# A graph network kernel: the first messages moved beside the sort of the list, one more source block kept back, and nine dense blocks moved from the last part to the first

## The chip, the cores and the metric

The kernel runs on one core of one Trainium2 chip. The metric is device time in microseconds of one launch. Five engines work side by side on their own instruction streams: TensorE (PE in the rows, PEld for its weight loads), VectorE (DVE), ScalarE (ACT), GpSimd (POOL) and SyncE (SP). Each takes its stream strictly in the order in which it was written, and they meet in semaphores only.

## What is computed

Nodes have 32 features, 100,000 of them; there are 25,000 edges, sorted by `dst`. Four graph layers follow one another, each ended by a layer norm over the features:

```python
x = LN(x + sum over edges with src=n of (relu([x[dst], ea16] @ W1 + b1) @ W2 + b2))        # L0
x = LN(x + attention of 4 heads: softmax over a node's edges of leaky(a_src + a_dst))      # L1
x = LN(x + (sum over edges of x[src]*w, summed at dst-of-rows) @ W)                        # L2
out = LN(x + GINE layer: relu(mlp((1+eps)*x + sum of relu(x[src] + ea32))))                # L3
```

A node that no edge touches passes through the same norms and the last layer's two matrices with nothing added. The kernel computes that for all nodes (the dense blocks, written straight to `out`) and computes the nodes with edges on edge rows, whose results it scatters over `out` at the end.

## The kernel before

**Layout.** 25,088 edge rows lie as 128 partitions (4 column groups of 32 features) by J = 6272 columns, cut into NB = 7 blocks of W = 896 columns. `S` holds rows of source nodes, `D` rows of destination nodes, `T1` and `T2` are work areas of the same size. PSUM is in two lanes (`ps[0]`, `ps[1]`); small results and the transposes of the sort use `pi`, which is `ps[1][1]`.

**Stages, in order of time.**
1. VectorE sorts (a bitonic network; TensorE turns the 128x128 tiles in `net_turn`, L986 and following, twice per level above 8): sources, positions, destinations; then `net_join` (L1025, L1539) finds which rows meet, and `net_sort(2, 16)` sorts the resulting list. GpSimd meanwhile gathers: `x` by `dst`, `attN` rows by edge (7 blocks, `ga`), then `x_src(range(EARLY))`, rows of `x` by source for the first EARLY = 4 blocks. ScalarE takes each gathered `attN` block apart (L778 to 784).
2. After the list is back from DRAM and its indices are set (`idx_rdy` 2), the first messages: per block b, TensorE turns 14 tiles (`edge_turns`), ScalarE copies them out (`edge_in`), TensorE multiplies (`edge_mlp`: 4 products of 896 columns, then 2 after ScalarE's two relus), VectorE adds the bias (L1736) and scans (L1643, a running sum). Blocks alternate between the lanes.
3. `forward_end`, the rows to `table`, and GpSimd's `updates(0)` (gather from `table`, scatter to `upd`). Beside it: `totals`, the layer norms of the first EARLY source blocks (`act_ln`, L672 to 677, and `ln_out`), then dense blocks 0 to 5 (`dense_end(0)`).
4. Norms of the destination rows (they read `upd`), the score, the remaining source blocks one by one (`turn_src` and `local` on lane 1; their rows come from `x_src(range(EARLY, NB))`, which GpSimd issues after `updates(0)`), the attention, `updates(1)` beside dense blocks 6 to 11, `updates(2)`.
5. Last part: dense blocks 12 to 48 (`dense_some(2, FILL[b])`) with seven steps `from4` between (L1850 adds gathered `row8` rows, TensorE turns them, ScalarE copies, VectorE scans). FILL says how many dense steps stand ahead of each. GpSimd gathers `row8` into two buffers: block b >= 2 may start only when VectorE's additions of block b-2 are done.
6. When the last dense block has landed in `out`, GpSimd scatters 196 tiles of source rows (`put(0)`), then 196 of destination rows (`put(1)`).

A dense block is 512 columns and 10 steps (`D_STEPS`), three in flight on three lanes (`DL`). `dense_order(a, e)` writes the interleaved order, and all engines follow the same one. `STEPS` counts what each kind of step adds to the lanes' semaphores of TensorE, ScalarE and VectorE.

Of the kernel before, what the change touches and what calls it, by code (L numbers as in the profile page):

```python
# [61 lines left out]
ND = -(-DJ // DW)  # L62
EARLY = 4
STAGES = SUB // 2 * HEADS
# [9 lines left out]
    "turn_in": (1, 1, 0, 0, 0), "ln_rows": (2, 3, 1, 1, 0), "rows_out": (1, 1, 0, 0, 1), "ln": (2, 3, 1, 0, 0),  # L74
    "mlp": (2, 1, 1, 0, 0), "edge": (5, 4, 1, 0, 0), "score": (1, 1, 0, 0, 0), "score_src": (1, 0, 0, 0, 0), "attend": (8, 0, 5, 0, 0),
    "scale": (1, 1, 1, 0, 0), "to_row4": (2, 1, 1, 0, 0), "from_row4": (2, 2, 2, 0, 0), "final": (1, 3, 2, 0, 0),
# [6 lines left out]

DENSE = ((0, 6), (6, 12), (12, ND))

# [11 lines left out]

FILL = (100, 42, 42, 42, 42, 42, 42)

# [8 lines left out]
def count_steps():  # L108
# [8 lines left out]
    for L in range(3):  # L117
        if L == 1:
            for b in range(SUB):
                step(b % 2, "attend", "msg", 1, b)  # L120
        elif L == 0:
            for b in range(NB):
                step(b % 2, "edge", "msg", 0, b)
        before["sums", L] = Count(*now[1])
# [38 lines left out]
def build(nc, x, src, dst, ea16, ea32, ew, w1a, b1a, w2a, b2a, watt, fcw, fcb, batt, wz, wzt, eps, wg, bg, out):  # L163
    ctx = ExitStack()
    with ctx:
# [119 lines left out]
        turn_rdy, turned = sem("turn_ready"), sem("turned")  # L285
        small_rdy, small_mm = sem("small_ready"), sem("small_mm")
        dchain = sem("dve_chain")
        srt_rdy = sem("sorted_ready")
# [33 lines left out]
        def blk(t, b, w=W):  # L322
            return t[:, b * w:(b + 1) * w]
# [326 lines left out]
        def _(act):  # L650
# [157 lines left out]

            def edge_in(b):

                l, n = b % 2, before["msg", 0, b]
                wait_pe(l, n.pe + 1)
                copy(l, blk(D, b), ps[l][1][:, 0:W])
                wait_pe(l, n.pe + 2)
                copy(l, AB[l][0:64, :], ps[l][0][0:64, 0:W])

            edge_in(0)
            for b in range(NB):
                if b + 1 < NB:
                    edge_in(b + 1)  # L820
                l, n = b % 2, before["msg", 0, b]
                act_relu(l, n.pe + 3, HB[l][:, :], 1, b1a_c)
                act_relu(l, n.pe + 4, X3[l][:, :], 0, b1a_c)
            for b in range(NB):
# [50 lines left out]
        def _(pe):  # L875
# [117 lines left out]

            def net_sort(h, top):
                cur, other = va, vb
                for k in range(1, top + 1):
# [3 lines left out]
                    if k > 8:  # L1000
                        net_turn(cur, h * SC)
                        cur, other = (other, cur) if n1 % 2 == 0 else (cur, other)
                        net_turn(cur, h * SC)
                        cur, other = other, cur
                    elif k % 2:
                        cur, other = other, cur
# [19 lines left out]
            def net_join():  # L1026
# [15 lines left out]
                r.then_inc(small_mm, 1)  # L1042

            pe.wait_ge(consts, N_CONST)
            net_sort(1, 15)
# [10 lines left out]
            net_join()  # L1056
            net_sort(2, 16)
            index_tiles((t0, t2), True)
# [28 lines left out]

            def edge_turns(b):

                l, n = b % 2, before["msg", 0, b]  # L1090
                begin(l, n)
                pe.wait_ge(d_rows, b + 1)
                turn_tiles(l, 1, lambda k: D[:, b * W + k * P:b * W + (k + 1) * P])
                turn_tiles(l, 0, lambda k: a16[:, (b * KB + k) * 64:(b * KB + k + 1) * 64], 64)

            def edge_mlp(b):

                l, n = b % 2, before["msg", 0, b]
                pe.wait_ge(act_n[l], n.act + 2)
                for g in range(2):  # L1100
                    o = ps[l][1 - g]
                    mm(o, wA[:, g, :], blk(D, b), stop=False)
                    mm(o, wE[:, g, :], AB[l][0:64, :], start=False).then_inc(pe_n[l], 1)
                pe.wait_ge(act_n[l], n.act + 3)
                pe.wait_ge(act_n[l], n.act + 4)
                mm(ps[l][1], wB[:, 0, :], HB[l][:, :], stop=False)
                mm(ps[l][1], wB[:, 1, :], X3[l][:, :], start=False).then_inc(pe_n[l], 1)

            def table_rows(L, t, w):
# [18 lines left out]

            cen = center[:, :]
            edge_turns(0)  # L1130
            for b in range(NB):
                if b + 1 < NB:
                    edge_turns(b + 1)
                edge_mlp(b)
            table_rows(0, T1, cen)
# [103 lines left out]
        def _(dve):  # L1239
# [286 lines left out]
            link(v.tensor_copy(srt[1], r[:, 0:SC]))  # L1526
            dve.sem_inc(srt_rdy, 1)
            def net_join(tab, query, i, loads):

# [91 lines left out]
            def carries(end, prod, largest):  # L1621

                for i in range(C - 1):
# [12 lines left out]
                    dve.sem_inc(cr_used, 1)  # L1636

            def scan_block(o, i, mask, b, back, w=W):

                d = slice(None, None, -1) if back else slice(None)  # L1640
                first = b == (NB - 1 if back else 0)
                at = (b + 1) * w if back else b * w - 1
                link(v.tensor_tensor_scan(blk(o, b, w)[:, d], blk(mask, b, w)[:, d], blk(i, b, w)[:, d],  # L1643
                                          0.0 if first else o[:, at:at + 1], ALU.mult, ALU.add))

# [86 lines left out]

            for b in range(NB):
                l, n = b % 2, before["msg", 0, b]
# [154 lines left out]
```

## Time and profile before

| | |
|---|---|
| median of 3 runs | 2438.6 us (2428.32 to 2439.34) |
| the profiled execution | 2441.1 us, its span 2439.1 us |
| busy: TensorE, VectorE, ScalarE, GpSimd | 970.3, 1249.8, 502.6, 1487.9 us |
| chain that ended last | VectorE 28%, TensorE 25%, GpSimd 23%, issue 13%, ScalarE 7%, DMA 3% |

No engine is busy throughout, so totals say little: the stages must be read one by one. A row of a timeline or of the chain begins with the start in us from the span's start and the duration; in square brackets stands how long the engine had been idle and what ended that.

### The profile page before, as it was taken

How to read it: one execution, taken by the hardware profiler on the slowest of the kernel's cores; microseconds unless marked ns; L12 is line 12 of the kernel's file. 1: busy time of each engine (PE TensorE's matmuls, PEld its weight loads, DVE VectorE, ACT ScalarE, POOL GpSimd, SP SyncE). 2: the span in 40 equal slices, each digit the busy share in tenths (PEclk: the TensorE clock that was granted, in tenths of full speed). 3: DMA queues.
4: the chain of work that ended last, by engine and by line, in shares of the span. 5: the costliest groups of instructions: out<-in, count | busy, mean ns of one | idle time of the engine just before them, and what ended most of it. 6: DMA issues, size and time to landing. Idle time of an engine off the chain costs nothing.

```text
span 2439.1 us, 13494 instructions
## 1 busy us (share of the span) xinstructions
PE 970.3 (40%) x3694; PEld 568.5 (23%) x3694; DVE 1249.8 (51%) x2407; ACT 502.6 (21%) x881; POOL 1487.9 (61%) x1462
## 2 busy tenths in 40 slices
PE   0101011013863575385566566276666266300000
PEld 0000000012341342133234344144444133100000
DVE  8777978875265512467332723777877712100000
ACT  0100000001221431002443132166655122100000
POOL 7777677777727675004730376706773577777777
PEclk9999999999986897597787689688988678655555
DMA  3741122221010220001110143213332000000000
GB/s 99 281 131 47 37 48 48 40 41 25 12 61 17 58 65 10 20 0 58 41 60 23 58 88 80 66 60 92 116 100 70 19 12 11 12 11 11 11 11 11
DMA packets 129349, 125.61 MB, mean 51 GB/s; under 512 B 79501, under 2 KB 99601, under 8 KB 129017
## 3 DMA queue, kind: packets, MB, share of 16 engines
q0 software_dynamic: 46208, 37.50, 7.7%
q1 hardware_dynamic: 43746, 58.29, 7.2%
q10 hardware_dynamic: 39312, 28.91, 3.9%
q8 instruction: 29, 0.48, 0.1%
q14 instruction: 54, 0.43, 0.1%
HBM read 59.44 MB, written 65.95 MB: 51 GB/s over the span
## 4 chain that ended last, share of the span: by engine, by line
DVE 28%; PE 25%; POOL 23%; issue 13%; ACT 7%; DMA 3%; POOLq 1%; DVEq 0%; ACTq 0%; SPq 0%
POOL out L559 16%; PE ps L879 11%; DVE rest L1374 7%; DVE rest L1375 5%; POOL work L554 4%; POOL upd L559 3%; ACT big L708 3%; PE ps L991 2%; DVE big L1643 2%; PE ps L950 2%; PE ps L945 2%; PE ps L942 2%; PE ps L951 1%; DVE rest L1369 1%; DVE rest L1396 1%
## 5 line engine op out<-in xcount | busy, mean ns | idle before, releaser
L554 POOL DMA_INDIRECT work<-table,from x132 | 146.0, 1106 | 367.8 <-issue 204.2
L559 POOL DMA_INDIRECT out<-rest,src_end x196 | 202.5, 1033 | 115.6 <-issue 62.1
L549 POOL DMA_INDIRECT big<-in_x,src_id x196 | 199.0, 1015 | 68.4 <-issue 68.4
L549 POOL DMA_INDIRECT big<-attN,edge_id x196 | 194.2, 991 | 72.1 <-issue 61.2
L991 PE MATMUL ps<-ident,rest 128*128 128x128 f32 x160 | 50.3, 442 | 465.8 <-DVEq L1367 464.1
L549 POOL DMA_INDIRECT big<-in_x,big x200 | 195.3, 977 | 61.7 <-issue 61.7
L559 POOL DMA_INDIRECT out<-big,dst_end x196 | 192.5, 982 | 66.1 <-issue 64.7
L549 POOL DMA_INDIRECT big<-row,src_row x112 | 117.8, 1052 | 124.7 <-DVE work L1850 76.4
L1612 DVE SCALAR_TENSOR_TENSOR big<-ps,cols,work 128x896 f32<-128x896 f32 x42 | 48.3, 1151 | 261.0 <-ACT work L677 261.0
L1374 DVE TENSOR_TENSOR rest<-rest 128x128 f32<-128x128 f32 (+1 forms) x510 | 171.4, 336 | 17.6
L1375 DVE TENSOR_TENSOR rest<-rest 128x128 f32<-128x128 f32 (+1 forms) x510 | 165.9, 325 | 0.0
L1334 DVE TENSOR_REDUCE inverse<-big 128x16 f32<-128x512 f32 x147 | 100.3, 686 | 87.1 <-ACT big L708 82.5
L991 PEld LDWEIGHTS ps<-ident,rest 128*128 128x128 f32 x160 | 25.6, 209 | 489.5 <-DVEq L1367 406.4
L879 PE MATMUL ps<-big,center 128*128 128x512 f32 x224 | 111.4, 638 | 32.8 <-DVE big L1830 18.2
L559 POOL DMA_INDIRECT upd<-work,home x88 | 96.4, 1096 | 26.8 <-issue 26.8
L549 POOL DMA_INDIRECT work<-row,src_row x84 | 95.2, 1133 | 28.4 <-issue 25.3
L950 PE MATMUL ps<-center,big 128*128 128x128 f32 x392 | 92.4, 322 | 35.4 <-ACT big L708 35.4
L879 PE MATMUL ps<-work,mean 128*128 128x512 f32 (+1 forms) x168 | 78.5, 592 | 52.5 <-ACT work L672 52.5
L782 ACT ACTIVATE big<-big 128x448 f32<-128x448 f32 x7 | 4.2, 598 | 450.3 <-DMA big<-attN,edge_id 450.3
L950 PEld LDWEIGHTS ps<-center,big 128*128 128x128 f32 x392 | 70.1, 224 | 80.1 <-ACT big L708 80.1
L672 ACT ACTIVATE work<-ps,cols 128x896 f32<-128x896 f32 x42 | 42.2, 1005 | 218.5 <-PE ps L879 155.4
L951 PE MATMUL ps<-center,big 128*128 128x128 f32 x392 | 86.7, 308 | 0.0
(318 smaller groups left out, 2536.7 us busy)
## 6 DMA issues: line engine op xcount, KB each, us to landing
row<-work SPq DMA_DIRECT2D x7, 1792.0 KB
big<-in_x ACTq DMA_DIRECT2D x49, 256.0 KB, 3.0
out<-big ACTq DMA_DIRECT2D x49, 256.0 KB, 2.2
table<-work SPq DMA_DIRECT2D x21, 448.0 KB, 2.5
attN<-big SPq DMA_DIRECT2D x8, 988.8 KB
work<-upd SPq DMA_DIRECT2D x14, 448.0 KB, 3.5
row<-big SPq DMA_DIRECT2D x7, 896.0 KB, 7.8
big<-in_x,big POOLq DMA_INDIRECT x200, 3.7
```

The source lines that it names most:

```text
L549: nc.gpsimd.indirect_dma_start(out=o, out_offset=None, in_=t, in_offset=bass.IndirectOffsetOnAxis(ap=index[:, m:m + 1], axis=0)).then_inc( ...
L554: nc.gpsimd.indirect_dma_start(out=o, out_offset=None, in_=t, in_offset=bass.IndirectOffsetOnAxis(ap=index[:, m:m + 1], axis=0), bounds_ch ...
L559: nc.gpsimd.indirect_dma_start(out=t, out_offset=bass.IndirectOffsetOnAxis(ap=index[:, m:m + 1], axis=0), in_=i, in_offset=None, bounds_ch ...
L708: nc.scalar.activation(o, i_, f, **k).then_inc(dact[l], 1)
L879: r = nc.tensor.matmul(o[:, a:e], w, i[:, a:e], start=start, stop=stop)
L942: r = nc.tensor.matmul(q, wX[:, 0, :], X, start=True, stop=True)
L950: nc.tensor.matmul(o, X[:, k * P:(k + 1) * P], center[:, :], start=True, stop=False)
L951: r = nc.tensor.matmul(o, A[:, k * P:(k + 1) * P], center[:, :], start=False, stop=True)
L991: r = nc.tensor.transpose(pi[:, a:a + P], t[:, a:a + P], ident[:, :])
L1334: go(v.tensor_reduce(s_, by_row(H), AXX, ALU.add))
L1374: v.tensor_tensor(b[:, :, 0, :], a[:, :, 0, :], a[:, :, 1, :], ALU.min)
L1375: link(v.tensor_tensor(b[:, :, 1, :], a[:, :, 0, :], a[:, :, 1, :], ALU.max))
```

## The change

- The steps of stage 2 are split (`edge_turns`, `edge_hidden`, `edge_out`) and moved ahead. Blocks 0 to 3 (AHEAD = 4), on both lanes, go between `net_join`'s last small product and `net_sort(2, 16)`; VectorE tells by the new semaphore `joined` that the join no longer needs `pi`. Blocks 4 to 6 use lane 0 alone (`edge_lane`) and stand between the turns of the levels 9 to 16 (`edges_beside`).
- The bias is added by ScalarE instead of VectorE (STEPS "edge": 5, 5, 0). VectorE keeps the scans: blocks 0 and 1 after the sort, where it waits for the list, the other five where the message stage was.
- ScalarE takes four `attN` blocks apart, then does the four message blocks, then the rest in turn.
- EARLY is 3 instead of 4.
- Dense blocks are split 15, 6, 28 instead of 6, 6, 37, and FILL is (10, 10, 30, 50, 50, 50, 50) instead of (100, 42, ...).

```diff
-EARLY = 4
+EARLY = 3
+AHEAD = 4
-    "edge": (5, 4, 1, 0, 0)
+    "edge": (5, 5, 0, 0, 0)
-DENSE = ((0, 6), (6, 12), (12, ND))
+DENSE = ((0, 15), (15, 21), (21, ND))
-FILL = (100, 42, 42, 42, 42, 42, 42)
+FILL = (10, 10, 30, 50, 50, 50, 50)
+def edge_lane(b):
+    return b % 2 if b < AHEAD else 0
 # ScalarE
+            for b in range(AHEAD):
+                rows_apart(b)
             act.wait_ge(ready, 2)
+            edge_in(0)
+            for b in range(AHEAD):
+                if b + 1 < AHEAD:
+                    edge_in(b + 1)
+                edge_hidden(b)
+                edge_out(b)
+            rows_apart(AHEAD)
+            for b in range(AHEAD, NB):
+                edge_in(b)
+                edge_hidden(b)
+                if b + 1 < NB:
+                    rows_apart(b + 1)
+                edge_out(b)
 # TensorE
+            def edges_beside(k):
+                turn = {9: AHEAD, 12: AHEAD + 1, 14: AHEAD + 2}
+                hidden = {10: AHEAD, 13: AHEAD + 1, 15: AHEAD + 2}
+                last = {11: AHEAD, 14: AHEAD + 1, 16: AHEAD + 2}
+                if k in last:
+                    edge_out(last[k])
+                if k in turn:
+                    edge_turns(turn[k])
+                if k in hidden:
+                    edge_hidden(hidden[k])
             net_join()
-            net_sort(2, 16)
+            pe.wait_ge(joined, 1)
+            edge_turns(0)
+            for b in range(AHEAD):
+                if b + 1 < AHEAD:
+                    edge_turns(b + 1)
+                edge_hidden(b)
+                edge_out(b)
+            begin(1, before["sums", 0])
+            net_sort(2, 16, edges_beside)
 # VectorE
                 small_mms()
                 link(v.tensor_copy(rm_c, pi[:, 512:514]))
+                dve.sem_inc(joined, 1)
...
                 dve.sem_inc(srt_rdy, 1)
+                for b in range(2):
+                    edge_sums(b)
                 dve.wait_ge(nb_in, 16 * loads)
...
-            for b in range(NB):
-                l, n = b % 2, before["msg", 0, b]
-                dve.wait_ge(pe_n[l], n.pe + 5)
-                one(v.tensor_scalar(blk(T1, b), ps[l][1][:, 0:W], b2a_c, None, ALU.add), l)
-                dve.wait_ge(dve_n[l], n.dve + 1)
-                scan_block(T1, T1, NS, b, False)
+            for b in range(2, NB):
+                edge_sums(b)
```

## Rows read from the trace of the kernel before

**Rows 1.** The page, part 4: shares of the chain that ended last, by engine.

```profile
DVE 28%; PE 25%; POOL 23%; issue 13%; ACT 7%; DMA 3%; POOLq 1%; DVEq 0%; ACTq 0%; SPq 0%
```

**Rows 2.** Stretches: busy (instructions) of PE, PEld, DVE, ACT, POOL; clock, DMA, GB/s.

```profile
589.00:695.00 106.00, 86.70 (x266) 42.96 (x266) 23.05 (x17) 26.31 (x28) 68.70 (x66) 0.96 0.08 15
...
1572.00:1911.20 339.20, 222.06 (x992) 139.46 (x992) 251.40 (x363) 196.96 (x458) 162.62 (x149) 0.86 0.28 84
```

**Rows 3.** Chain in order of time, first messages: start, us, what.

```profile
589.71 5.78 PE ps L891 x28
...
595.49 6.62 PE ps L879 x16
...
603.28 3.25 PE ps L879 x8
...
607.82 1.72 PE ps L891 x14
...
609.54 6.62 PE ps L879 x16
```

**Rows 4.** Timeline of ACT: the copy ending block 3's taking apart.

```profile
419.76 0.96 ACT L784 ACTIVATE big<-big 128x896 f32<-128x896 f32 x1
```

**Rows 5.** Timeline of DVE: join's end, list back, first operation behind the scans.

```profile
407.35 0.16 DVE L1564 COPY cols<-ps 128x2 f32<-128x2 f32 x1 [1.16 <-PE ps L1041]
...
585.16 0.29 DVE L1283 TENSOR_SCALAR rest<-rest 98x256 int32<-98x256 int32 x1 [3.81 <-DMA rest<-list]
...
694.90 0.15 DVE L1625 COPY cols<-big 128x1 f32<-128x1 f32 x1
```

**Rows 6.** Timeline of PE: turns inside the sort of the list.

```profile
465.04 1.11 PE L991 MATMUL ps<-ident,rest 128*128 128x128 f32 x4 [57.73 <-DVEq L1367]
...
489.49 1.11 PE L991 MATMUL ps<-ident,rest 128*128 128x128 f32 x4 [7.99 <-DVEq L1367]
```

**Rows 7.** Line 942 by stretches: PE busy (x), PEld busy (x), clock, DMA, GB/s.

```profile
1575.00:1600.00 25.00, 4.15 (x4) 1.00 (x4) 0.50 0.18 50
...
1616.90:1652.05 35.15, 5.63 (x10) 1.49 (x10) 1.00 0.23 75
```

**Rows 8.** Line 1643: durations in ns min/median/max, first and last start.

```profile
L1643 DVE TENSOR_TENSOR_SCAN big<-not_start,big x29: 1791/2083/2085, 607.7 to 1887.3; 128x896 f32<-128x896 uint8 x21, 128x784 f32<-128x784 uint8 x8
```

**Rows 9.** Groups of POOL, 528.4 to 677.6: busy us, mean, idle before.

```profile
L549 POOL DMA_INDIRECT big<-in_x,src_id x112 | 115.2, 1029 | 34.1 <-issue 34.1
```

**Rows 10.** Timeline of POOL: the first gather of the first updates.

```profile
718.19 1.01 POOL L554 DMA_INDIRECT work<-table,from  x1 [40.68 <-SPq L498]
```

**Rows 11.** Timeline of ACT, 770:860: early norms, two dense stores, next norm.

```profile
772.31 1.01 ACT L672 ACTIVATE work<-ps,cols 128x896 f32<-128x896 f32 x1 [1.02 <-PE ps L879]
...
778.18 1.01 ACT L672 ACTIVATE work<-ps,cols 128x896 f32<-128x896 f32 x1 [1.02 <-PE ps L879]
...
818.29 0.35 ACTq L698 DMA_DIRECT2D out<-big  x1
...
825.32 0.35 ACTq L698 DMA_DIRECT2D out<-big  x1
...
857.51 1.01 ACT L672 ACTIVATE work<-ps,cols 128x896 f32<-128x896 f32 x1 [7.28 <-PE ps L907]
```

**Rows 12.** Chain in order of time: two late source blocks begin.

```profile
937.71 3.26 PE ps L879 x8
...
952.69 5.26 PE ps L879 x8
```

**Rows 13.** Line 1850, additions of `from4` from the first buffer: columns as above.

```profile
L1850 DVE TENSOR_TENSOR work<-big x8: 1081/1084/1086, 1657.5 to 1884.6; 128x896 f32<-128x896 f32 x8
```

**Rows 14.** Timeline of POOL: first gather of block 2, last of block 6; first scatter.

```profile
1659.81 0.94 POOL L549 DMA_INDIRECT big<-row,src_row  x1 [76.44 <-DVE work L1850]
...
1856.53 1.16 POOL L549 DMA_INDIRECT big<-row,src_row  x1 [0.30 <-issue]
...
1911.25 1.32 POOL L559 DMA_INDIRECT out<-rest,src_end  x1 [53.55 <-DMA out<-big]
```

More of the change, by code:

```diff
@@ L74 @@
     "turn_in": (1, 1, 0, 0, 0), "ln_rows": (2, 3, 1, 1, 0), "rows_out": (1, 1, 0, 0, 1), "ln": (2, 3, 1, 0, 0),
-    "mlp": (2, 1, 1, 0, 0), "edge": (5, 4, 1, 0, 0), "score": (1, 1, 0, 0, 0), "score_src": (1, 0, 0, 0, 0), "attend": (8, 0, 5, 0, 0),
+    "mlp": (2, 1, 1, 0, 0), "edge": (5, 5, 0, 0, 0), "score": (1, 1, 0, 0, 0), "score_src": (1, 0, 0, 0, 0), "attend": (8, 0, 5, 0, 0),
     "scale": (1, 1, 1, 0, 0), "to_row4": (2, 1, 1, 0, 0), "from_row4": (2, 2, 2, 0, 0), "final": (1, 3, 2, 0, 0),
@@ L122, in count_steps @@
             for b in range(NB):
-                step(b % 2, "edge", "msg", 0, b)
+                step(edge_lane(b), "edge", "msg", 0, b)
         before["sums", L] = Count(*now[1])
@@ L286, in build @@
         small_rdy, small_mm = sem("small_ready"), sem("small_mm")
+        joined = sem("join_read")
         dchain = sem("dve_chain")
@@ L775, in dense_end, with rows_apart @@
                     act.wait_ge(dst_[l], 16 * dense_blocks(l, e))
-            for b in range(NB):
+            def rows_apart(b):
                 act.wait_ge(ga[b % 2], 16 * C * KB * (uses(b) + 1))
@@ L784, in _, with edge_in, edge_hidden, edge_out @@
                 nc.scalar.activation(blk(D, b).rearrange("p (m f) -> p m f", f=F), rows[:, :, XD:XD + F], ACT.Copy).then_inc(d_rows, 1)
-            act.wait_ge(ready, 2)
+            def edge_in(b):
+                l, n = edge_lane(b), before["msg", 0, b]
+                wait_pe(l, n.pe + 1)
+                copy(l, blk(D, b), ps[l][1][:, 0:W])
+                wait_pe(l, n.pe + 2)
+                copy(l, AB[l][0:64, :], ps[l][0][0:64, 0:W])
+            def edge_hidden(b):
+                l, n = edge_lane(b), before["msg", 0, b]
+                act_relu(l, n.pe + 3, HB[l][:, :], 1, b1a_c)
+                act_relu(l, n.pe + 4, X3[l][:, :], 0, b1a_c)
+            def edge_out(b):
+                l, n = edge_lane(b), before["msg", 0, b]
+                wait_pe(l, n.pe + 5)
+                one(nc.scalar.activation(blk(T1, b), ps[l][1][:, 0:W], ACT.Identity, bias=b2a_c), l)
+            for b in range(AHEAD):
+                rows_apart(b)
+            act.wait_ge(ready, 2)
+            edge_in(0)
[11 more added lines that the diff above has]
+                edge_out(b)
             def act_to4(b):
@@ L807, in act_last @@
                 one(nc.scalar.activation(v, v, ACT.Exp, scale=-0.5), l)
-            def edge_in(b):
-                l, n = b % 2, before["msg", 0, b]
[L812 to L823, printed above, removed]
             for b in range(NB):
@@ L992, in net_turn, with net_sort @@
                 r.then_inc(turned, 1)
-            def net_sort(h, top):
+            def net_sort(h, top, meanwhile=None):
                 cur, other = va, vb
@@ L1004, in net_sort @@
                         cur, other = other, cur
+                        if meanwhile:
+                            meanwhile(k)
                     elif k % 2:
@@ L1042, in net_join, with edge_turns, edge_hidden, edge_out @@
                 r.then_inc(small_mm, 1)
+            def edge_turns(b):
+                l, n = edge_lane(b), before["msg", 0, b]
+                begin(l, n)
+                pe.wait_ge(d_rows, b + 1)
+                turn_tiles(l, 1, lambda k: D[:, b * W + k * P:b * W + (k + 1) * P])
+                turn_tiles(l, 0, lambda k: a16[:, (b * KB + k) * 64:(b * KB + k + 1) * 64], 64)
+            def edge_hidden(b):
+                l, n = edge_lane(b), before["msg", 0, b]
+                pe.wait_ge(act_n[l], n.act + 2)
+                for g in range(2):
+                    o = ps[l][1 - g]
+                    mm(o, wA[:, g, :], blk(D, b), stop=False)
+                    mm(o, wE[:, g, :], AB[l][0:64, :], start=False).then_inc(pe_n[l], 1)
+            def edge_out(b):
+                l, n = edge_lane(b), before["msg", 0, b]
+                pe.wait_ge(act_n[l], n.act + 3)
+                pe.wait_ge(act_n[l], n.act + 4)
+                mm(ps[l][1], wB[:, 0, :], HB[l][:, :], stop=False)
+                mm(ps[l][1], wB[:, 1, :], X3[l][:, :], start=False).then_inc(pe_n[l], 1)
+            def edges_beside(k):
[8 more added lines that the diff above has]
+                    edge_hidden(hidden[k])
             pe.wait_ge(consts, N_CONST)
@@ L1086, in carries_packed @@
                 pe.wait_ge(cr_used, shifts[0])
[L1088 to L1107, printed above, removed]
             def table_rows(L, t, w):
@@ L1129, in _ @@
             cen = center[:, :]
[L1130 to L1134, printed above, removed]
             table_rows(0, T1, cen)
@@ L1527, in _, with scan_block, edge_sums @@
             dve.sem_inc(srt_rdy, 1)
+            def scan_block(o, i, mask, b, back, w=W):
+                d = slice(None, None, -1) if back else slice(None)
+                first = b == (NB - 1 if back else 0)
+                at = (b + 1) * w if back else b * w - 1
+                link(v.tensor_tensor_scan(blk(o, b, w)[:, d], blk(mask, b, w)[:, d], blk(i, b, w)[:, d],
+                                          0.0 if first else o[:, at:at + 1], ALU.mult, ALU.add))
+            def edge_sums(b):
+                dve.wait_ge(act_n[edge_lane(b)], before["msg", 0, b].act + 5)
+                scan_block(T1, T1, NS, b, False)
             def net_join(tab, query, i, loads):
@@ L1636, in carries @@
                     dve.sem_inc(cr_used, 1)
[L1638 to L1644, printed above, removed]
             def lift(mask, o):
@@ L1731, in totals @@
                     sum_fix(o, QB, b).then_inc(tot_n, 1)
-            for b in range(NB):
-                l, n = b % 2, before["msg", 0, b]
-                dve.wait_ge(pe_n[l], n.pe + 5)
-                one(v.tensor_scalar(blk(T1, b), ps[l][1][:, 0:W], b2a_c, None, ALU.add), l)
-                dve.wait_ge(dve_n[l], n.dve + 1)
-                scan_block(T1, T1, NS, b, False)
+            for b in range(2, NB):
+                edge_sums(b)
             forward_end(0, T1)
```

## The prediction

> **What bounds the kernel now.** I read the page's chain first [rows 1]: VectorE, TensorE and GpSimd each have about a quarter of it, so the bound changes from stage to stage and the sum has to be made by stages. Then I cut the span at the stages' borders. From 589 to 695 the first messages run: TensorE is busy 86.70 of 106 us, VectorE 23.05 [rows 2]. From 1572.0 to 1911.2 the last dense part runs: 339.2 us, VectorE busy 251.40, TensorE 222.06, GpSimd only 162.62 [rows 2]. From 1911.25 GpSimd alone scatters to the end, 527.9 us of a span of 2439.1, started by the landing of the last dense store [rows 14]. Nothing in the change touches those scatters, so every microsecond by which the last dense store comes sooner ends the program sooner. That is the path I follow.
>
> **Part 1: the messages leave their place.** The place begins at 589.7 with the first turns [rows 3] and ends at 694.9, where VectorE takes up what stands behind the seventh scan [rows 5]: 105.2 us. What stays there is five scans of 2.08 us [rows 8], with their hand-over about 2.15 each, 10.8 us. Gain if nothing else moved: 94.4 us.
>
> Against it stands what the sort of the list now waits for. VectorE reads the join's last product at 407.35 [rows 5] and then works alone until its first turn, at 465.04, so TensorE has 57.7 us without work [rows 6]. The four blocks are put in that hole. They can't start at 407: ScalarE first takes four gathered blocks apart, and the fourth is done at 420.72 (419.76 + 0.96) [rows 4]; two copies of 0.9 later, near 422.6, the first products may begin. From products to products a block takes 14.05 us (595.49 to 609.54) [rows 3]. The first begins on a TensorE that has stood idle, which I price at 2.6 us (below). The fourth has no turns of a next block and no wait for them ahead of it, 3.1 us less (607.82 + 1.72 − 606.5). So its products begin near 422.6 + 2.6 + 3 × 14.05 − 3.1 = 464.3, its last product ends 6.62 + 1.16 + 3.25 later at 475.3, and TensorE also waits for ScalarE's last copy, until 476.6. VectorE's whole chain of the sort stands behind that turn: **11.6 us late**.
>
> Blocks 4 to 6 stand between the turns of the sort, where TensorE stands idle for 7.99 us [rows 6]. Turns (2.9 us for 14 when slow, half of 5.78; 1.72 when fast) and the last products (3.25, up to 6.0 slow) fit [rows 3]. The four products of a block, 6.62 us at the fast clock, would fit; with 2.6 us for a slow start they take 9.2, 1.2 us too much, three times: 3.6, less 0.7 for the last, whose gap is wider. At level 14 last products, a copy by ScalarE and the turns of block 6 share one gap: 3.25 to 6.0, 1.3, 1.72 to 2.9, so 6.3 to 10.2; I take 1.5 us over. ScalarE waits in its queue for gathered rows ahead of each of these copies, but the next gap is a whole level later. The two scans behind the sort (4.3 us) stand against 3.81 us in which VectorE waits for the list [rows 5]: 0.6. Together the sort ends 11.6 + 2.9 + 1.5 + 0.6 = **16.6 us** later, bounds 3 (every product at full clock, the four blocks met by the hole) and 64 (below). Part 1 gives 94.4 − 16.6 = **77.8 us**.
>
> The 2.6 us: a product of 512 columns takes 0.56 us busy in a stretch granted the full 2.4 GHz and 1.04 in one granted 1.2 GHz (5.63 / 10 and 4.15 / 4), a ratio of 1.85 [rows 7]. The 28 turns that open the messages took 0.206 us each, the next 14 0.123 [rows 3], so TensorE was slow for those 5.8 us after an idle time and fast behind them; 5.8 us at 1.85 lose 2.7. The turns in the sort, 1.11 us for four or 0.28 each [rows 6], are no fast ones. The first products behind the 28 turns took 6.62 us, as the later ones did [rows 3], so turns alone had brought the clock up. The Trainium skill (TensorE: Matmul & The Clock Gate, Part 4: PE-mode transpose) says that turns don't do that. The trace disagrees; by the rule the sum would stay as it is, by the row up to 2 us of it could be spared, as turns stand directly ahead of the products in each gap.
>
> Is GpSimd ready for the earlier updates? They began at 718.19 [rows 10]; now they would at 640.4. Its 112 gathers by source took 149.3 us [rows 9]; with EARLY = 3 there are 84, 112 us, done at 640.4. The two meet within a microsecond. That is what the smaller EARLY buys, and a delay of the updates costs nothing anyway (part 2).
>
> **Part 2: nine more blocks and one fewer norm in the first dense part.** Three dense blocks in flight deliver one each 7.03 us (818.29 to 825.32) [rows 11], with GpSimd busy beside them: 9 × 7.03 = 63.3 us. One early norm less: 5.9 us sooner (772.31 to 778.18) [rows 11]. Before, the dense part's last ScalarE operation ended at 850.2 and the engine then stood 7.28 us until 857.51, for the rows updated by GpSimd [rows 11]. Now the dense part ends some 57 us behind the updates and the wait is only for its own stores; I take 3 us off, bounds 0 and 5. The late source blocks become four: one more cycle of 15.0 us (937.71 to 952.69) [rows 12], of which I take off 2 (between 0 and 3) for score products that only change place: 13. Their rows are gathered in time: GpSimd takes up the four lots before 857.5 (what ScalarE waited for by then was its last update), 112 gathers of 1.33 us end before 1007 in the old times, and the block that needs the last lot comes at 937.7 + 54 + 3 × 15 = 1037. So part 2 costs 63.3 − 5.9 − 3 + 13 = **67.4 us**, bounds 60 and 75. The wait that covered the dense blocks in this stage was already full with six; the nine are paid in full.
>
> **Part 3: nine blocks fewer at the end.** VectorE works through the order that all engines share. The 339.2 us [rows 2] are 37 × 7.03 = 260.1, and seven `from4`. The first additions start at 1657.5, the last at 1883.6 (the last row start, 1884.6, is the second of the pair) [rows 13]: 226.1 / 6 = 37.7 us per 42 steps, which are 29.5 us of dense work and 8.2 of `from4`. The rest, 21.7 us, is the filling and emptying of the pipeline. With 28 blocks: 196.8 + 57.4 + 21.7 = 275.9, so 63.3 us less. Two `from4` now fall in the first 20 steps, where VectorE waits for others between dense steps; I take 2 us for that: **65 us**, bounds 55 and 75.
>
> Does GpSimd keep up? Before, it stood 76.44 us until the first additions freed its buffer [rows 14]. Now these come after 10 steps, near 1586, and five lots follow. Five lots took 197.9 us, 39.6 each (1659.81 to 1856.53 + 1.16) [rows 14], so they end near 1785. VectorE wants lot 2 near 1635 (it lands near 1628), lot 3 near 1678 (1667), lot 6 near 1808 (1785). Each margin is 7 us or more, and it grows, for 50 steps and a `from4` take 43.3 us.
>
> **The sum.** Against the profiled span of 2439.1: −77.8 + 67.4 − 65 = −75.4, so 2363.7. The profiled execution took 2441.1 and the median is 2438.6; −75 on the median is **2363**. Moving the nine blocks is worth about nothing (67.4 paid, 65 back); the gain is the messages'.
>
> **The rivals.**
> *B, TensorE stays slow beside the sort.* At 1.2 GHz four products take 12.2 us, two 6.0, a block 23.6: the fourth of the batch is out at 514, 49 us late, and each gap is overrun by 4.2, with level 14 15 us in all: 64 instead of 16.6, so 2411. The turns in the sort speak for it, the messages before, fast once their first turns were done, against it. The Trainium skill (TensorE: Matmul & The Clock Gate, Part 1) has the array at half rate after idling and at full rate after staying busy; the rows agree (0.206 and 0.123 us), and by the same section short idle times between groups can pull it back, which is B. Chance 0.14 for 2392 to 2430.
> *C, more is hidden.* The batch runs without a slow start and overlaps the hole (sort 8 us late instead of 16.6), the two early `from4` vanish in the pipeline's filling (10 us), the extra late block costs 10: 2344. Chance 0.12 for 2330 to 2347.
> *D, slower than before.* With the early `from4` the end hangs on GpSimd's chain of lots in two buffers: lot b waits for additions b−2, additions b for lot b, and dense steps stand behind those in all three queues. Its end is 1586 + 5g + 44, with g the us per lot, against 1847 by the dense work. It takes over at g = 43.4, and the gain of 75 is gone at g = 58; at 60 the kernel would take 2447. The lots of before, beside dense stores, took 39.6. Chance 0.03.
> *E, the change doesn't do what it says*: the sort waits and the last part waits a little too, 2427 to 2445, about no change. Chance 0.03.
>
> **How the numbers follow.** The forecast, 2347 to 2392, has 0.68. The range 2345 to 2395 adds the edges of B and C and holds about 0.8; its low end is C's, its high end takes in a third of the way to B. This measurement can tell about 0.5% (12 us) from no change: faster 0.94, same 0.03, slower 0.03.
>
> **What would show it.** The page after: no block products between the list's indices and `forward_end`; before the sort's first turn VectorE waits some 12 us; at levels 10, 13, 15 it waits a little over 1 us more than at the others; the first dense part is 63 us longer at 7.03 us a block; GpSimd no longer stands 76 us; the first scatter to `out` near 1836. The prediction falls if the sort ends over 30 us late, if a dense block of the first fifteen takes over 7.5 us, or if VectorE waits for a gathered lot.

## The result and the profile after

The changed kernel takes 2376.22 us (median of 4, 2371.57 to 2379.32) against 2436.86 us of the kernel before (the median of four launches now); the ratio is 0.9756, with an interval of 0.9726 to 0.9785. The profiled execution took 2377.25 us, its span 2375.5. It is faster as forecast, but by 60.6 us instead of 75 by the medians, and 13 us above the 2363 forecast. The profiled spans, from which the stages are read below, differ by 63.6 us, against 75.4 in the forecast's sum.

The page of the changed kernel, part 4, the shares of the chain that ended last, answers [rows 1]:

```profile
POOL 33%; PE 26%; DVE 15%; issue 15%; ACT 8%; DMA 3%; POOLq 0%; ACTq 0%; DVEq 0%; SPq 0%
```

GpSimd has the largest share now. By line, the scatters to `out` are 16.6% of the chain and the gathers into `big` 12.8%; L908, the helper through which most of TensorE's products go, in every stage, is another 12.5%. For the stages, first TensorE's timeline at the join and in the list's sort, which answers [rows 3] and [rows 6]:

```profile
407.23 5.17 PE L920 MATMUL ps<-ident,big 128*128 128x128 f32 x28 [0.31 <-DVEq L1628]
422.70 3.36 PE L908 MATMUL ps<-big,wA 128*128 128x512 f32 x4 [10.30 <-ACT work L665]
425.99 3.35 PE L908 MATMUL ps<-work,wE 64*128 64x512 f32 x4
429.27 2.92 PE L908 MATMUL ps<-big,wA 128*128 128x512 f32 x4
432.12 1.77 PE L908 MATMUL ps<-work,wE 64*128 64x512 f32 x4
435.08 4.92 PE L908 MATMUL ps<-work,wB 128*128 128x512 f32 x8 [1.19 <-ACT work L688]
...
442.67 1.67 PE L908 MATMUL ps<-big,wA 128*128 128x512 f32 x4
...
475.54 4.94 PE L908 MATMUL ps<-work,wB 128*128 128x512 f32 x8 [1.19 <-ACT work L688]
481.58 0.66 PE L1020 MATMUL ps<-ident,rest 128*128 128x128 f32 x4 [1.10 <-ACT big L812]
...
538.24 1.12 PE L1020 MATMUL ps<-ident,rest 128*128 128x128 f32 x4 [4.82 <-DVEq L1417]
539.15 3.19 PE L908 MATMUL ps<-big,wA 128*128 128x512 f32 x4
542.27 3.35 PE L908 MATMUL ps<-work,wE 64*128 64x512 f32 x4
545.55 3.35 PE L908 MATMUL ps<-big,wA 128*128 128x512 f32 x4
548.84 3.35 PE L908 MATMUL ps<-work,wE 64*128 64x512 f32 x4
552.12 1.11 PE L1020 MATMUL ps<-ident,rest 128*128 128x128 f32 x4
...
592.40 1.12 PE L1020 MATMUL ps<-ident,rest 128*128 128x128 f32 x4 [6.41 <-DVEq L1417]
```

The turns of blocks 0 and 1 start at 407.23, as soon as the join is through. Then TensorE stands 10.30 us idle for ScalarE. ScalarE in turn is not busy with taking rows apart: it has stood 34.69 us, until 419.44, for the gathered rows of block 3, which it takes ahead of the messages. The first products take 3.36 and 3.35 us where the same ones of block 1 take 1.67 and 1.77: the engine has fallen to its half clock (granted 0.50 from 422.7 to 430) and comes back in the middle of block 0. The first turn of the sort, at 465.04 before, comes at 481.58. Inside the sort all four products of block 5 (539.15 to 552.19) run at the half clock and the turn behind them comes late. The last turn is at 592.40; in the kernel before it was at 572.82:

```profile
572.82 1.11 PE L991 MATMUL ps<-ident,rest 128*128 128x128 f32 x4 [6.46 <-DVEq L1367]
```

VectorE's timeline, which answers [rows 5]: the two early scans fill the wait for the list, and behind the five others the chain goes on at 620.70 instead of 694.90.

```profile
601.16 4.14 DVE L1583 TENSOR_TENSOR_SCAN big<-not_start,big 128x896 f32<-128x896 uint8 x2
605.34 0.29 DVE L1333 TENSOR_SCALAR rest<-rest 98x256 int32<-98x256 int32 x1
...
610.05 10.61 DVE L1583 TENSOR_TENSOR_SCAN big<-not_start,big 128x896 f32<-128x896 uint8 x5
620.70 0.15 DVE L1691 COPY cols<-big 128x1 f32<-128x1 f32 x1
```

GpSimd's groups from 528.7 to 645.8 (as [rows 9]), and its timeline where the first updates begin (as [rows 10]):

```profile
L556 POOL DMA_INDIRECT big<-in_x,src_id x84 | 91.7, 1091 | 25.6 <-issue 25.6
```

```profile
646.00 1.21 POOL L561 DMA_INDIRECT work<-table,from  x1 [0.30 <-issue]
```

The updates start 0.30 us behind the gathers: GpSimd's own queue holds them, not the table. ScalarE's timeline shows two stores of the first dense part (as [rows 11]), one block in 7.03 us, as before:

```profile
737.44 0.35 ACTq L705 DMA_DIRECT2D out<-big  x1
...
744.47 0.35 ACTq L705 DMA_DIRECT2D out<-big  x1
```

GpSimd's timeline in the last part (as [rows 14]): the first gather from `row8` (1504.45 before), the first of block 2, which no longer waits 76 us, and the first scatter:

```profile
1495.60 0.99 POOL L556 DMA_INDIRECT big<-row,src_row  x1 [10.78 <-issue]
...
1576.86 0.94 POOL L556 DMA_INDIRECT big<-row,src_row  x1 [4.56 <-DVE work L1904]
...
1847.44 1.44 POOL L566 DMA_INDIRECT out<-rest,src_end  x1 [71.87 <-DMA out<-big]
```

From the first `row8` gather to the first scatter are 351.8 us; they were 406.8. Stretches of the last part (as [rows 2]): all of it, then the 50 steps and one `from4` between the additions of blocks 3 and 4, and of blocks 5 and 6.

```profile
1561.30:1845.10 283.80, 187.46 (x774) 115.49 (x774) 196.59 (x277) 151.89 (x350) 162.57 (x148) 0.78 0.28 83
1667.20:1718.30 51.10, 36.85 (x135) 22.70 (x134) 33.94 (x50) 26.59 (x63) 39.82 (x38) 0.70 0.34 100
1762.60:1806.90 44.30, 30.06 (x135) 18.42 (x134) 33.73 (x50) 26.67 (x63) 10.54 (x9) 0.85 0.22 69
```

VectorE is busy 33.94 and 33.73 us in the two segments, ScalarE 26.59 and 26.67. TensorE does the same 135 instructions in 36.85 and in 30.06 us: the granted clock was 0.70 in one, 0.85 in the other, and the segments took 51.1 and 44.3 us.

Where the time went, from stage to stage: 74.2 us gained up to the end of the forward scans, 65.4 given back up to the first `row8` gather, 55.0 gained up to the first scatter, nothing behind it. That makes 63.8, against 63.6 between the spans.

### The profile page after: what moved, and what is told of

It is laid out like the page before. It is cut to its first block, busy times and chain, and to the rows that moved or that the text cites. A ratio compares the mean times of both kernels' runs of the same rounds, so it can differ in the third digit from the quotient of the medians.

```text
span 2375.5 us, 13496 instructions
## 1 busy us (share of the span) xinstructions
PE 983.2 (41%) x3694; PEld 571.5 (24%) x3694; DVE 1242.0 (52%) x2400; ACT 508.3 (21%) x888; POOL 1497.1 (63%) x1462
## 4 chain that ended last, share of the span: by engine, by line
POOL 33%; PE 26%; DVE 15%; issue 15%; ACT 8%; DMA 3%; POOLq 0%; ACTq 0%; DVEq 0%; SPq 0%
POOL out L566 17%; POOL big L556 13%; PE ps L908 12%; ACT big L715 4%; DVE big L1583 3%; PE ps L974 2%; PE ps L971 2%; PE ps L979 2%; POOL work L561 2%; PE ps L980 2%; POOL upd L566 2%; DVE rest L1424 1%; ACT work L679 1%; PE ps L936 1%; DVE rest L1425 1%
## 5 line engine op out<-in xcount | busy, mean ns | idle before, releaser
L556 POOL DMA_INDIRECT big<-in_x,src_id x196 | 206.3, 1053 | 67.5 <-issue 67.5
L908 PE MATMUL ps<-big,center 128*128 128x512 f32 x224 | 108.2, 623 | 33.7 <-DVE big L1884 18.2
L908 PE MATMUL ps<-work,mean 128*128 128x512 f32 (+1 forms) x168 | 79.9, 601 | 52.5 <-ACT work L679 52.5
L974 PE MATMUL ps<-big,wG 128*128 128x512 f32 x98 | 67.5, 777 | 38.1 <-ACT big L715 38.1
```

What stands on the lines that cost most here:

```text
L556: nc.gpsimd.indirect_dma_start(out=o, out_offset=None, in_=t, in_offset=bass.IndirectOffsetOnAxis(ap=index[:, m:m + 1], axis=0)).then_inc( ...
L908: r = nc.tensor.matmul(o[:, a:e], w, i[:, a:e], start=start, stop=stop)
L974: r = nc.tensor.matmul(q, wG[:, 1, :], H, start=True, stop=True)
```

## The experiments

Three questions: what each part is worth by itself; why the last part brought 55 and not 65; and why the sort was 20 us late and not 17.

**The messages alone**, with EARLY as before, then with the new EARLY.

```diff
 # changed kernel, run e1
-EARLY = 3
+EARLY = 4
-DENSE = ((0, 15), (15, 21), (21, ND))
+DENSE = ((0, 6), (6, 12), (12, ND))
-FILL = (10, 10, 30, 50, 50, 50, 50)
+FILL = (100, 42, 42, 42, 42, 42, 42)
 # run e2: the same, but EARLY stays 3
```

> Messages beside the sort, but EARLY 4, dense blocks 6/6/37 and FILL as before. Theory A (the stages add up on one path of VectorE, TensorE and ScalarE): 74 us less, about 2363, as the forward end comes 74 us sooner. Theory B (GpSimd's queue takes over): its 112 gathers by source, 1.39 us each beside the sort, end near 685, so the first updates start only 33 us sooner than the 718.19 of before and everything behind them shifts by 33: about 2404. In the trace the first gather of the updates then starts at 685 with no idle time before it.

> As the changed kernel (EARLY 3, messages beside the sort), but dense blocks 6/6/37 and FILL as before. Theory A (moving nine blocks is worth nothing: paid in the first part, given back in the last): about 2376, as the changed kernel. Theory B (the first updates and then four lots of gathers by source set the pace once the dense part no longer covers them): the updates end at 783, the last lot lands near 932, 22 us after TensorE wants it: 72 less, 13 and 22 more, about 2400. Then the nine blocks are worth 24 us by covering GpSimd.

The first took 2403.95 us, ratio 0.9843 (0.9818 to 0.9868); the second 2401.18, ratio 0.9838 (0.9817 to 0.9858). Both are theory B. In the first, GpSimd's timeline shows the last gather by source and right behind it the first of the updates, at 685.73; TensorE's list of waits in the second, from 850 to 1000, shows the other end of the same queue:

```profile
684.48 0.94 POOL L556 DMA_INDIRECT big<-in_x,src_id  x1 [0.30 <-issue]
685.73 1.01 POOL L561 DMA_INDIRECT work<-table,from  x1 [0.31 <-issue]
```

```profile
PE ps L920 <- DMA big<-in_x,src_id: 20.2, 1, 20.2
```

With four early blocks, the gathers by source stand ahead of the updates in the queue and let through only 33 of the 74 us. With three, the updates start at 645 but a fourth late lot stands behind them, and TensorE waits 20.2 us for its rows. Either way GpSimd takes a good part of what the messages brought. With the nine blocks and their FILL moved on top, 2376: they are worth 20 to 25 us here (by the ratios 0.9838 to 0.9756 and by the medians). In the changed kernel's trace the wait of 20.2 us is gone from the same stretch: the nine blocks keep the engines at work while GpSimd catches up.

**The dense blocks alone.**

```diff
 # kernel before, run e3
-EARLY = 4
+EARLY = 3
-DENSE = ((0, 6), (6, 12), (12, ND))
+DENSE = ((0, 15), (15, 21), (21, ND))
-FILL = (100, 42, 42, 42, 42, 42, 42)
+FILL = (10, 10, 30, 50, 50, 50, 50)
```

> The kernel before with EARLY 3, dense blocks 15/6/28 and FILL 10,10,30,50..., messages at their old place. Theory A (nine blocks cost 66 to 67 us in front and bring 65 behind): about 2439. Theory B (they bring only 55 behind, because the granted clock of TensorE in the last part is 0.77 instead of 0.86): about 2448. The trace shows in either case whether the last part lasts 276 or 285 us.

2459.19 us (ten launches, 2443.81 to 2466.58), ratio 1.0065 (1.0043 to 1.0087): slower by a little, but by more than theory B said. The first `row8` gather comes 69.9 us later than before (1574.31), the first scatter 19.7 later (1930.93), so 50 us came back. Its last part:

```profile
1642.20:1928.60 286.40, 190.46 (x774) 117.77 (x774) 196.53 (x277) 152.11 (x350) 163.12 (x148) 0.77 0.28 82
```

286.4 us at a clock of 0.77, like the changed kernel's 283.8 at 0.78. The same edit costs 16 us where the messages stand in their old place and brings 20 to 25 where they have moved.

**The place of the gathered rows.**

```diff
-FILL = (10, 10, 30, 50, 50, 50, 50)
+FILL = (100, 30, 30, 30, 30, 30, 30)
```

> The changed kernel with FILL (100, 30, 30, 30, 30, 30, 30): the first gathered rows wait for a hundred dense steps again. Theory A (engines' work sets the end of the last part, the place of the gathered rows is of no matter): the same as the changed kernel, 2376 or a few us less. Theory B (GpSimd's five lots in two buffers become the chain): first additions near 1646, five lots of 39.6 end near 1846, the last additions, and then the stores, behind them: the first scatter to the output 10 to 15 us later, 2388.

2391.23 us, ratio 0.9801 (0.9756 to 0.9846); theory B. The interval touches the changed kernel's (0.9726 to 0.9785), but the four launches, from 2384.44 on, all lie above that kernel's four. GpSimd's timeline: the stand of 76 us is back, and the lots end at 1852.5. VectorE's: the last additions wait 6.12 us for the landing.

```profile
1653.01 0.94 POOL L556 DMA_INDIRECT big<-row,src_row  x1 [76.45 <-DVE work L1904]
...
1851.52 0.94 POOL L556 DMA_INDIRECT big<-row,src_row  x1 [0.30 <-issue]
1864.32 1.02 POOL L566 DMA_INDIRECT out<-rest,src_end  x1 [11.86 <-DMA out<-big]
```

```profile
1854.67 2.09 DVE L1904 TENSOR_TENSOR work<-big 128x896 f32<-128x896 f32 x2 [6.12 <-DMA big<-row,src_row]
```

So the early `from4` are needed once 28 blocks are left: otherwise GpSimd's chain of lots in two buffers sets the end. The scatters start 17 us later (1864.32 against 1847.44), of which 1.7 us were already there at the first `row8` gather (1497.30).

**TensorE's clock in the last part.** Products that nobody reads, into a PSUM bank that is free in this part; they are work on top, and the outputs stay what they were:

```diff
 # TensorE, last part, run e5
+            def idle_products(n, o, i):
+                for _ in range(n):
+                    nc.tensor.matmul(o, center[:, :], i, start=True, stop=True)
...
                 begin(1, n)
+                idle_products(2, ps[0][1][:, DW:2 * DW], final_s[:, 0:DW])
                 pe.wait_ge(dve_n[1], n.dve + 1)
                 turn_tiles(1, 0, ...)
+                idle_products(1, ps[0][1][:, DW:2 * DW], final_s[:, 0:DW])
                 pe.wait_ge(dve_n[1], n.dve + 2)
                 turn_tiles(1, 1, ...)
+                idle_products(2, ps[0][1][:, DW:2 * DW], final_s[:, 0:DW])
 # run e9: the same with 8 columns instead of DW = 512
 # run e10: the five products of 512 columns in the kernel before
```

> The changed kernel with five products of 512 columns that nobody reads, in each from4 of the last part: two ahead of the first wait for VectorE's additions, one between the turns, two behind them (a spare PSUM bank). Theory A (the last part is long because TensorE's granted clock falls at the waits of each from4; 0.777 in the changed kernel, 0.861 before): the clock rises to 0.85 or more, the segments of 50 steps that took 47 and 51 us come to 44, the last part shrinks from 283 us by 3 to 9. Theory B (the clock is only a sign; the order of waits at from4 sets the time): the 35 products are paid or hidden, the last part stays at 283 or grows by up to 20 us.

> As the run with five unread products in each from4, but each product has 8 columns instead of 512: the same instructions in the same places, nearly no work. Theory A (it was TensorE's activity, and with it the granted clock, that shortened the last part from 283 to 255 us): clock again 0.73 to 0.81, last part 275 to 291 us, kernel near 2376. Theory B (the place or number of instructions, a shift of the queues against each other, did it): last part near 255, kernel near 2348.

> The kernel before with the same five products of 512 columns in each from4 of its last part. Theory A (the clock is what lengthens a last part): 37 blocks of 7.03 and the 58 us that the other kernel's last part has beside its blocks (254.6 less 28 x 7.03) give 318 us instead of 336, the kernel 15 to 20 us faster than before, about 2420. Theory B (only the new FILL with its early from4 suffers): 0 to 5 us.

With the products the kernel takes 2347.94 us, ratio 0.9623 (0.9602 to 0.9644): 28 us less for 35 products more (each counts as two instructions). I had expected 3 to 9. With 8 columns each it takes 2364.27 (0.9688, 0.9663 to 0.9712), the kernel before with the products 2423.7 (0.9948, 0.9927 to 0.9968). Their last parts, from the end of the mask scans to the last dense store, in this order:

```profile
1560.40:1815.80 255.40, 178.33 (x844) 105.86 (x844) 195.96 (x277) 152.35 (x350) 168.05 (x148) 0.96 0.31 92
```

```profile
1565.00:1834.80 269.80, 180.89 (x844) 117.30 (x844) 196.50 (x278) 152.33 (x350) 162.91 (x148) 0.84 0.30 87
```

```profile
1567.70:1885.20 317.50, 220.35 (x1060) 131.59 (x1060) 249.80 (x360) 196.74 (x458) 167.88 (x148) 0.97 0.31 89
```

VectorE is busy 195.96 and 196.50 us in the first two and 196.59 in the changed kernel. What changes is TensorE: more instructions (844) in less busy time (178.33 us against 187.46), at a clock of 0.96 instead of 0.78. The added ones alone are 35.01 us of the 178.33, so the same 774 instructions as before took 143.3 us of TensorE instead of 187.5. The small products aren't neutral, against theory A: the clock rose to 0.84 and the part took 269.8 us. They don't bring 255 either, against theory B. But the length follows the clock: 292.2 us at 0.73 (the run with products in the sort, below), 286.4 at 0.77, 283.8 at 0.78, 275.8 at 0.81 (the run with ScalarE's other order, below), 269.8 at 0.84, 255.4 at 0.96. The first four have the same last part, with no product added in it. The run with the FILL of a hundred steps, 296.4 at 0.76, is ten us longer than 286.4 at 0.77: there the rows were waited for as well. The kernel before gets 317.5 us at 0.97 against 339.2 at 0.86 [rows 2], a stretch whose bounds lie 2.5 us further apart. With the clock up, `from4`, filling and emptying are 255.4 less 28 blocks of 7.03, or 58.6 us; 37 blocks of 7.03 and that are 318.7, close to the 317.5. The products change the clock and fill waits at once, so clock and order of waits are not fully parted; but the small products stand in the same places, and with little work in them they bring less than half.

**ScalarE's order ahead of the messages.**

```diff
 # ScalarE, run e6
-            for b in range(AHEAD):
+            for b in range(AHEAD - 1):
                 rows_apart(b)
...
                 edge_out(b)
+                if b == 0:
+                    rows_apart(AHEAD - 1)
```

> The changed kernel, but ScalarE takes only three gathered blocks apart ahead of the messages and the fourth behind message block 0. Theory A (the batch of four starts when block 3's rows are apart, 422.7, and the sort waits for its end): the first products start near 412 to 414, the sort's first turn comes at 473 instead of 481.6, the kernel is 8 to 9 us faster, about 2368. Theory B (the sort's delay is made elsewhere, or GpSimd's 84 gathers by source, which end at 645.7, hold the first updates): the first updates start no sooner and the end moves by 0 to 2 us only; with 15 dense blocks in front the updates are not waited for, so A should hold even where they are held.

2359.68 us (six launches, 2343.87 to 2372.39), ratio 0.9668 (0.9633 to 0.9703): 16 us less, twice what I expected. TensorE's timeline:

```profile
407.65 6.13 PE L922 MATMUL ps<-ident,big 128*128 128x128 f32 x28 [0.31 <-DVEq L1630]
413.61 1.67 PE L910 MATMUL ps<-big,wA 128*128 128x512 f32 x4
...
460.38 3.25 PE L910 MATMUL ps<-work,wB 128*128 128x512 f32 x8 [1.19 <-ACT work L688]
465.25 0.63 PE L1022 MATMUL ps<-ident,rest 128*128 128x128 f32 x4 [1.63 <-DVEq L1419]
```

The products follow the turns without an idle time, the first take 1.67 us, and the sort's first turn comes at 465.25, where it stood before the change. Both the 9 us of waiting for ScalarE and the 7 us of half clock are gone from the batch. At the first `row8` gather 12.3 us of that are left (1483.32 against 1495.60). The other 6 of the 18 us between the profiled executions arise behind that gather, where this edit changes nothing: the last part took 275.8 us at a clock of 0.81, instead of 283.8 at 0.78. GpSimd's first updates still start at 647.1, behind its gathers, and what stands behind the fifteen blocks moves forward all the same.

**Products between the turns of the sort**, and all edits together.

```diff
 # TensorE, run e7
+            def idle_in_sort(n):
+                for _ in range(n):
+                    nc.tensor.matmul(ps[1][0][:, 0:DW], center[:, :], D[:, 0:DW], start=True, stop=True)
...
                         net_turn(cur, h * SC)
                         cur, other = (other, cur) if n1 % 2 == 0 else (cur, other)
+                        if meanwhile:
+                            idle_in_sort({10: 1, 11: 2, 12: 3, 13: 4, 14: 4, 15: 5}.get(k, 0))
...
                 if k in hidden:
                     edge_hidden(hidden[k])
+                idle_in_sort({9: 3, 11: 3, 12: 5}.get(k, 0))
 # run e8: the edits of e5, e6 and e7; run e11: those of e5 and e6
```

> The changed kernel with products that nobody reads between the turns of the list's sort (1 to 5 in the gaps of levels 9 to 15 that are free). Theory A (the four products of message block 5 took 13.0 us instead of 6.6 because TensorE had fallen to 1.2 GHz, which made the sort 4.8 us late): they take 6.6, turns inside the sort 0.66 instead of 1.11, the sort's last turn comes 5 to 15 us sooner. Theory B (the products fill the gaps that they are put in and the clock does not hold): the sort ends as late or up to 10 us later.

> The three edits together. If each does what theory A says and they add up: 8 + 5 + 5 us less than the changed kernel, 2355 to 2360. If one of them turns out wrong, the sum of the others, minus its loss.

> The changed kernel with the fourth gathered block taken apart behind message block 0 and the five products in each from4, without the products in the sort. Theory A (the products in the sort took its last turn 7 us forward, and that reaches the end): 2336, 7 us more than with all three. Theory B (something behind the sort takes these 7 us back): 2329, the same as with all three.

Alone, the products in the sort do what theory A says there: block 5's products take the full clock, the sort takes 102.2 us from its first to its last turn instead of 110.8, and the last turn is at 584.35 instead of 592.40. Part of the 8 us is chance: in five other runs with the sort of the changed kernel (the two with the messages alone, the other FILL, both kinds of product in the last part) it takes 105.0 to 109.4 us and its last turn comes between 585.72 and 592.01.

```profile
537.76 1.67 PE L908 MATMUL ps<-big,wA 128*128 128x512 f32 x4
539.36 1.77 PE L908 MATMUL ps<-work,wE 64*128 64x512 f32 x4
...
545.93 0.66 PE L1020 MATMUL ps<-ident,rest 128*128 128x128 f32 x4 [1.40 <-DVEq L1425]
...
584.35 1.12 PE L1020 MATMUL ps<-ident,rest 128*128 128x128 f32 x4 [6.40 <-DVEq L1425]
```

But the kernel took 2378.97 us, ratio 0.9742 (0.9717 to 0.9767), no less than the changed kernel. The 8 us are gone before the last part begins:

```profile
1495.18 0.99 POOL L556 DMA_INDIRECT big<-row,src_row  x1 [12.57 <-issue]
```

That is 0.4 us ahead of the changed kernel's 1495.60; the three runs that change nothing but the last part (the other FILL, both kinds of product there) have this gather between 1492.69 and 1497.39. On top of that the last part of the profiled run was long:

```profile
1562.20:1854.40 292.20, 198.36 (x774) 123.12 (x774) 196.76 (x277) 152.37 (x350) 165.80 (x148) 0.73 0.27 81
```

With the other two edits the products in the sort do count. All three take 2329.28 us, ratio 0.9547 (0.9526 to 0.9569), where I had expected 2355 to 2360; without those in the sort it is 2339.32, ratio 0.9601 (0.9577 to 0.9625). The first `row8` gather comes at 1472.04 with them and at 1484.57 without. Why the 8 us are lost on the way alone and kept there stays open. The version with all three is the fastest of the study, 47 us under the changed kernel. Its last part:

```profile
1540.60:1796.20 255.60, 178.52 (x844) 105.85 (x844) 195.98 (x277) 152.36 (x350) 168.24 (x148) 0.96 0.31 92
```

## Why the prediction was right or wrong

**The batch of four in the hole.** I had the first products at 422.6, and they came at 422.70. The sort's first turn should have been 11.6 us late and was 16.5 late. The term that missed is the 2.6 us for a slow start: the four first products took 11.2 us instead of 9.2, and the half clock came back twice, in the last products of blocks 0 (4.92) and 3 (4.94 instead of 3.25). I had priced every block like the first of the kernel before, 3.25 for its last products. The same trace has them at 4.94 in two of the seven blocks, 3 and 6:

```profile
645.58 4.94 PE L879 MATMUL ps<-work,wB 128*128 128x512 f32 x8 [1.19 <-ACT work L681]
...
686.55 4.94 PE L879 MATMUL ps<-work,wB 128*128 128x512 f32 x8 [1.19 <-ACT work L681]
```

In six other runs with the same batch the first turn came between 477.37 and 482.57, so 12 to 17.5 us late: the size of this term differs from execution to execution. The run with ScalarE's other order removes it together with the wait.

**The gaps of the sort.** 4.4 us expected, 3.0 measured (from the first to the last turn 110.8 us, 107.8 before). The pattern was another one: I charged each of three blocks a little, and one block, fully at the half clock, cost 4.8, while the others cost little and fast turns gave back the rest. That too is one execution of several: in the five other runs with this sort, from its first turn to its last, it took between 2.8 us less and 1.7 us more than the 107.8 of before. Scans in the wait for the list: 0.5 against 0.6. Part 1 as a whole: 74.2 against 77.8.

**GpSimd at the first updates.** I had 112 us for 84 gathers; they took 117.3, 1.39 each instead of 1.33, so the updates start at 646.0, not 640.4. That this would cost nothing behind fifteen blocks fits the run with ScalarE's other order, where the updates start no sooner and the stages behind them do, by 12.3 us.

**The first dense part and the late block.** 67.4 forecast, 65.4 measured. A block took 7.03 us, as priced.

**The last part.** This is the step that missed by most: 65 forecast, 55.0 measured. I took 8.2 us per `from4` and 21.7 for filling and emptying as constants of the work and read them off a last part that ran at a clock of 0.86. They contain half-clock time. In the changed kernel the clock was 0.78, and the segments of 50 steps took 47.5, 51.1, 44.3 and 44.3 us instead of 43.3. Four runs have this same last part with nothing added in it, and its length was 275.8 us at 0.81, 283.8 at 0.78, 286.4 at 0.77 and 292.2 at 0.73. The forecast's 275.9 is thus within what the stage can do; what failed is a price without the clock that it holds for. The last parts with 37 blocks ran at 0.86 and 0.89. That seven `from4` among fewer blocks interrupt TensorE more often and so lower its clock fits this, but no run shows it by itself. The 2 us that I took off for `from4` steps in the pipeline's filling can't be told apart from it. The runs with unread products show how much half-clock time there was: at 0.96 the same work takes 255 us.

**What the gain was put down to.** I wrote that moving the nine blocks is worth about nothing and the gain is the messages'. Counted against the kernel before, nearly so (65 paid, 55 back); as a statement of what each edit is worth it was wrong. The messages alone brought 37 to 40 us (by the medians; 38 and 39 by the ratios), the blocks alone cost 16, together they bring 60. "The wait was already full with six" holds for the old place of the messages only: once the engines come 74 us sooner, GpSimd's queue is the wait, and more blocks are what covers it.

**The rivals.** B had the right mechanism, a TensorE at 1.2 GHz beside the sort, and it held for one block in three and for parts of two others; I had not looked for it in the last part, where it cost most. The Trainium skill (TensorE: Matmul & The Clock Gate, Part 1) describes how short idle times between groups pull the array back; the last part agrees, with 0.78 where the waits of `from4` are empty and 0.96 where products fill them. D's mechanism came true only in the run with a hundred steps ahead of the first `from4`, and cost 15 us there. In the kernel as changed, the lots kept ahead of VectorE, as worked out (block 2's started at 1576.86, no stand of 76 us). C and E did not occur.

## What to carry to other kernels

A stage's length read from a trace holds the granted clock of that trace. Where TensorE waits often for others, read the clock beside the busy times before taking an overhead as a constant, and try a few unread products in the waits. When a stage is moved off the path, ask whose queue ends the next wait: here it was GpSimd's gathers, and work that looks only shifted (the nine blocks) is what covered them. And an engine that serves two things in order (ScalarE, taking rows apart and serving the messages) is worth a look first: a change of three lines took 16 us off by the medians; of the 18 between the traces, 12 come from the stages that it moved. One execution of a stage is not its length, either: the same last part took from 275.8 to 292.2 us.

## What the runs showed that I had not expected

Thirty-five products of 512 columns that nobody reads took 28 us off. Even with 8 columns each they raised the mean clock of the last part from 0.78 to 0.84 and took 12 us off. Turns by TensorE do bring its clock up, as far as durations tell: in the run with ScalarE's other order the 28 turns took 6.13 us, or 0.22 each, against 0.125 in the next group of 14, and the products right behind them 1.67 us; the same products 10.3 us of idle time later took 3.36. The granted clock in the profile reads 1.00 through the slow turns too, so here it doesn't show their level. The Trainium skill (TensorE: Matmul & The Clock Gate, Part 4: PE-mode transpose) has it that the full clock doesn't engage for transposes in TensorE's transpose mode; for these turns the trace disagrees. What stays open is why the small products do as much as they do, and what sets the clock of a stage from one execution to the next (0.73 to 0.81 with the same last part); neither was tried.
